# One-hot keys and normalization reciprocals in a PSUM strip, 2 KB table runs, and the group checks at turns 10 to 17

## The edit

Before each comparison a small VectorE copy puts the 112 x 8 keys into columns 416 to 431 of PSUM tile `p_m[1]`, and the comparison reads them there, with the node numbers still in SBUF. The reciprocal of the deviation is written to the same tile, and the normalization becomes a scalar_tensor_tensor that reads it as a broadcast tensor. The host lays x out so that dense loads and stores of both stages have 2 KB runs (those of the destination stage had 256-byte runs), and lays out padded keys and source columns, so that the memsets, a permutation and two turns on TensorE go; a permutation of the gather indices comes in at turn 9. The group checks move from turns 0, 3 and 5 to turns 10, 13 and 15.

```diff
+KEY_AT, RSTD_AT = 416, 448
-        def rows_of(table, side, k):
-            at = table[STEP * 2 * k:STEP * (2 * k + 2), :]
-            if side == 0:
-                return at.rearrange("(b p t) d -> p b (t d)", b=2, p=P)
-            return at.rearrange("(s p) d -> p s d", p=P)
+        def rows_of(table, k):
+            return table[STEP * 2 * k:STEP * (2 * k + 2), :].rearrange("(b p t) d -> p b (t d)", b=2, p=P)
...
-            v.memset(node_i[:, :], PAD).then_inc(s_pad, 1)
...
-            dve.wait_ge(s_src, 64)
-            permute(node_i, 7, 3)
+            dve.wait_ge(s_src, 16)
             encode()
...
+            def key_at(k):
+                return p_m[1][0:WP, KEY_AT + PER * (k % 2):KEY_AT + PER * (k % 2 + 1)]
+
+            def keys_to_psum(side, m):
+                k = BLOCKS * side + m
+                dve.wait_ge(win_in[k % WRING], win_count(k))
+                v.tensor_copy(key_at(k), win[k % WRING][0:WP, :, KEY]).then_inc(keys_up, 1)
...
-                dve.wait_ge(win_in[k % WRING], win_count(k))
+                dve.wait_ge(keys_up, k + 1)
                 v.scalar_tensor_tensor(hots[side][m % HRING][0:WP, :, :],
-                                       win[k % WRING][0:WP, :, KEY:KEY + 1].to_broadcast([WP, PER, UNIT]), -float(STEP * m),
+                                       key_at(k).unsqueeze(2).to_broadcast([WP, PER, UNIT]), -float(STEP * m),
                                        node_of[0:WP, :].rearrange("p (s n) -> p s n", n=UNIT), ALU.add, ALU.is_equal).then_inc(hot_ok, 1)
...
                 if valid(n - SRC_ADD):
                     add_dense(0, n - SRC_ADD)
+                if valid(n - SRC_HOT):
+                    keys_to_psum(0, n - SRC_HOT)
...
-                if n == 0:
-                    dst_group_starts()
                 if n == 1:
                     rows_above()
+                if n == 9:
+                    dve.wait_ge(s_dcols, 16)
+                    permute(gi[1], 3, 7)
+                    v.tensor_copy(rowmax[:, :], eps_t[:, :]).then_inc(s_drows, 1)
                 if n == 3:
                     group_starts()
+                if n == 10:
+                    dst_group_starts()
+                if n == 13:
+                    group_checks()
+                if n == 15:
                     v.reduce_sum(wrong1[:, :], wrong[:, :], AX.X).then_inc(s_wrong, 1)
-                if n == 5:
                     dve.wait_ge(s_wsum, 1)
-                    v.tensor_scalar(fast[:, :], p_u[0:1, COLS - 1:COLS], 0.0, None, ALU.is_equal).then_inc(s_fast, 1)
+                    v.tensor_scalar(fast[:, :], p_m[1][0:1, 0:1], 0.0, None, ALU.is_equal).then_inc(s_fast, 1)
...
-                    v.reciprocal(rstd[n % 2][:, :], sd[n % 2][:, :]).then_inc(rstd_ok, 1)
+                    up = p_m[1][:, RSTD_AT + BT * (n % 2):RSTD_AT + BT * (n % 2 + 1)]
+                    v.reciprocal(up, sd[n % 2][:, :]).then_inc(rstd_ok, 1)
                     dve.wait_ge(rstd_ok, n + 1)
                     for t in range(BT):
-                        last = v.tensor_scalar(hn[n % 2][:, t, :], xa[(BLOCKS + n) % XRING][:, t, :], mv[n % 2][:, t, 0:1], rstd[n % 2][:, t:t + 1],
-                                               ALU.subtract, ALU.mult)
+                        last = v.scalar_tensor_tensor(hn[n % 2][:, t, :], xa[(BLOCKS + n) % XRING][:, t, :], mv[n % 2][:, t, 0:1],
+                                                      up[:, t:t + 1].to_broadcast([P, D]), ALU.subtract, ALU.mult)
...
                 for n in range(BLOCKS + DST_ADD):
+                    if valid(n - DST_HOT):
+                        keys_to_psum(1, n - DST_HOT)
                     if valid(n):
                         moments(n)
...
-            pe.wait_ge(s_dplane, 1)
-            turn_columns(p_z[0], ds_f)
-            turn_columns(p_z[1], dn_f).then_inc(s_dturn, 1)
...
+    padded = _np.zeros((BLOCKS * STEP, D), _np.float32)
+    padded[:N] = laid['x']
+    laid['x'] = _np.ascontiguousarray(padded.reshape(BLOCKS, PER, P, D).transpose(0, 2, 1, 3)).reshape(BLOCKS * STEP, D)
```

More of the change, by code:

```diff
@@ L176, in build @@
         start_f = sb("start_f", [1, GROUPS])
+        near_f = sb("near_f", [1, GROUPS])
         wrong = sb("wrong", [P, 6])
@@ L182, in build @@
         source_i = sb("source_i", [P, BT], I32)
+        srow_a = sb("srow_a", [P, BT], I32)
+        srow_b = sb("srow_b", [P, BT], I32)
         stage_i = sb("stage_i", [P, BT], I32)
@@ L264, in build @@
         copied, keyed = sem("records_copied"), sem("keys_copied")
+        keys_up = sem("window_keys_in_psum")
         rec_out = several("rec_out", RRING)
@@ L346, in _ @@
         def _(sp):
[L347 to L354, removed]
+            sp.dma_start(node_i[:, :], src_keys).then_inc(s_src, 16)
+            sp.dma_start(dn_i[:, :], dst_lines).then_inc(s_dstl, 16)
             for to, of in ((0, 0), (1, 2), (2, 1)):
@@ L365, in _ @@
             sp.dma_start(wb_s[D:D + 1, :], as_row(b)).then_inc(s_w, 16)
-            sp.wait_ge(s_dpad, 1)
             full = E // COLS
-            for t, a in ((dn_i, dst), (ds_i, src)):
-                sp.dma_start(t[0:full, :], as_rows(a[0:full * COLS])).then_inc(s_dstl, 16)
-                sp.dma_start(t[full:full + 1, 0:E - full * COLS], as_row(a[full * COLS:E])).then_inc(s_dstl, 16)
+            sp.dma_start(dcol_i[:, :], dst_cols).then_inc(s_dstl, 16)
+            sp.dma_start(gi[1][:, :], src_cols).then_inc(s_dcols, 16)
             sp.dma_start(pair[0:full - 1, :], as_rows(dst[COLS - 1:COLS - 1 + (full - 1) * COLS])[:, 0:2]).then_inc(s_dstl, 16)
@@ L408, in load_dense @@
                     sp.wait_ge(added, BLOCKS * side + max(2 * k - 2, 0))
[L409 to L413, removed]
+                sp.dma_start(din[k % 2][:, :, :], rows_of(table, k)).then_inc(d_in[side][k % 2], 16)
             def store_dense(side, k, table):
                 sp.wait_ge(added, BLOCKS * side + 2 * k + 2)
-                sp.dma_start(rows_of(table, side, k), pair_rows(dout[k % ORING], side)).then_inc(d_out[side][k % ORING], 16)
+                sp.dma_start(rows_of(table, k), dout[k % ORING][:, :, :]).then_inc(d_out[side][k % ORING], 16)
             for k in range(2):
@@ L460, in step @@
                     def step(n):
[L461 to L466, removed]
+                        sp.dma_start(buf_rows(din[0]), looped_rows(table, n)).then_inc(g_dense_in[side], 16)
                         sp.wait_ge(g_dense_ok[side], n + 1)
@@ L488, in _ @@
                 sp.wait_ge(g_pad, 1)
[L489 to L494, removed]
+                sp.dma_start(node_i[:, :], dst_keys).then_inc(g_dst_in, 16)
                 sp.wait_ge(s_row, 4)
@@ L655, in _ @@
             s.copy(group_of[:, :], base_i[:, :]).then_inc(s_cast, 1)
-            act.wait_ge(s_dpad, 1)
-            act.wait_ge(s_dstl, 96)
+            act.wait_ge(s_dstl, 64)
             s.copy(dn_f[:, :], dn_i[:, :]).then_inc(s_dcast, 1)
-            s.copy(ds_f[:, :], ds_i[:, :]).then_inc(s_dplane, 1)
+            s.copy(rn[1][:, :], dcol_i[:, :]).then_inc(s_dplane, 1)
             act.wait_ge(s_dcast, 1)
@@ L672, in _ @@
             act.wait_ge(s_cast, 2)
[L674 to L677, removed]
             act.wait_ge(s_base, 1)
             for h, row in enumerate(p_s[1]):
-                last = s.copy(start_f[:, 400 * h:400 * (h + 1)], row[0:1, 0:400])
+                last = s.copy(near_f[:, 400 * h:400 * (h + 1)], row[0:1, 0:400])
             last.then_inc(s_near, 1)
@@ L869, in dst_group_starts, with group_checks @@
                 dve.wait_ge(s_cast, 2)
-                v.scalar_tensor_tensor(start_row[1][:, :], start_f[:, :], float(ROW), limit[:, :], ALU.mult, ALU.min)
-                v.scalar_tensor_tensor(over2[:, :], start_f[:, :], float(ROW), limit[:, :], ALU.mult, ALU.is_gt)
-                link(v.tensor_tensor(over[:, 0:LAST], start_f[:, 1:LAST + 1], start_f[:, 0:LAST], ALU.subtract))
+                v.scalar_tensor_tensor(start_row[1][:, :], near_f[:, :], float(ROW), limit[:, :], ALU.mult, ALU.min)
+                v.scalar_tensor_tensor(over2[:, :], near_f[:, :], float(ROW), limit[:, :], ALU.mult, ALU.is_gt)
+                link(v.tensor_tensor(over[:, 0:LAST], near_f[:, 1:LAST + 1], near_f[:, 0:LAST], ALU.subtract))
                 link(v.scalar_tensor_tensor(over[:, 0:LAST], over[:, 0:LAST], float(WP), over2[:, 0:LAST], ALU.is_gt, ALU.add))
                 link(v.reduce_sum(wrong[0:1, 1:2], over[:, 0:LAST], AX.X))
-                link(v.tensor_scalar(wrong[0:1, 5:6], start_f[:, LAST:LAST + 1], float(E), None, ALU.not_equal))
+                link(v.tensor_scalar(wrong[0:1, 5:6], near_f[:, LAST:LAST + 1], float(E), None, ALU.not_equal))
             def group_starts():
-                last = LAST
                 dve.wait_ge(s_near, 2)
                 v.scalar_tensor_tensor(start_row[0][:, :], start_f[:, :], float(ROW), limit[:, :], ALU.mult, ALU.min).then_inc(s_start, 1)
+            def group_checks():
+                last = LAST
```

(52 more changed lines are left out.)

26 lines of the change are left out of this document (8 added, 18 removed).

## The program it belongs to

```python
h0 = relu(layernorm(x))                      # the first layer reads only its number of rows
s    = segment_sum(edge_attr, src, N)        # 32 columns
mx   = segment_max(edge_attr, src, N)        # 0 where a node has no edge
mean = s / max(count, 1)
h = relu(concat([s, mx, mean, u[0]]) @ W1 + b1)
x = x + h @ W2 + b2
h = relu(layernorm(x))
x = x + relu(segment_sum(h[src], dst, N) @ W.T + b)
```

## The kernel as it stood

| | before |
|---|---|
| median of 3 runs | 1318.56 us |
| profiled execution, its own time | 1316.21 us |
| its span in the trace | 1314.3 us |
| VectorE (DVE) busy | 1028.1 us, 78% |
| TensorE (PE) busy | 990.4 us, 75% |
| GpSimd (POOL) busy | 825.9 us, 63% |
| ScalarE (ACT) busy | 281.7 us, 21% |
| DMA packets; of them under 512 B | 492905; 424121 |

### Profiler output for the unedited kernel

The page is one execution under the profiler, slowest core; times in us unless marked ns, Lnnn a source line. Parts: engine busy times, 40 slices in busy tenths (PEclk is TensorE's granted clock), DMA queues, the critical chain, the costliest instruction groups (busy, mean ns, idle before and its releaser), DMA issues. The chain is left out here.

```text
span 1314.3 us, 20596 instructions
## 1 busy us (share of the span) xinstructions
PE 990.4 (75%) x5826; PEld 778.5 (59%) x5826; DVE 1028.1 (78%) x2531; ACT 281.7 (21%) x683; POOL 825.9 (63%) x823
## 2 busy tenths in 40 slices
PE   0131036999999999999899724988888888878888
PEld 0010023777677677777677613776667677766767
DVE  8888988898898899989889434676676767776675
ACT  0451041222222222222222111111111111111110
POOL 3000056777777777777775077777777777777760
PEclk9995556898899899999989856888888978898989
DMA  1000023788888888888888675898888989899877
GB/s 48 0 0 0 1 57 80 176 221 212 194 231 214 210 218 231 213 219 218 206 203 220 173 131 120 179 201 190 191 194 186 198 182 197 193 203 206 191 164 159
DMA packets 492905, 217.96 MB, mean 166 GB/s; under 512 B 424121, under 2 KB 455837, under 8 KB 492787
## 3 DMA queue, kind: packets, MB, share of 16 engines
q1 hardware_dynamic: 357442, 134.88, 43.0%
q10 hardware_dynamic: 110256, 62.42, 18.1%
q0 software_dynamic: 25088, 19.32, 8.9%
HBM read 136.97 MB, written 79.45 MB: 165 GB/s over the span
## 5 line engine op out<-in xcount | busy, mean ns | idle before, releaser
L572 POOL DMA_INDIRECT xa<-in_edge_attr_dram,gi x392 | 410.1, 1046 | 240.9 <-ACT gi L735 112.7
L591 POOL DMA_INDIRECT xa<-node_table,gi x392 | 400.4, 1021 | 156.9 <-issue 149.6
L1189 DVE BATCH_NORM_STATS2 stat<-xa 128x6 f32<-128x64 f32 x392 | 59.0, 213 | 168.3 <-DMA xa<-node_table,gi 168.2
L715 ACT ACTIVATE hid<-p_z,bias_z 128x512 f32<-128x512 f32 x98 | 113.4, 1157 | 259.9 <-issue 233.7
L1422 PE MATMUL p_g<-ident,hn 128*128 128x128 f32 x196 | 47.8, 332 | 118.7 <-DVE hn L1202 118.4
L1381 PE MATMUL p_m<-w_s,hid 128*128 128x64 f32 x784 | 112.1, 289 | 29.5 <-ACT hid L715 29.0
L1124 DVE SCALAR_TENSOR_TENSOR oneh<-win,node_of 112x1024 f32<-112x1024 f32 x98 | 121.1, 1235 | 5.2 <-DMA win<-records 5.2
L1124 DVE SCALAR_TENSOR_TENSOR shared<-win,node_of 112x1024 f32<-112x1024 f32 x98 | 117.1, 1195 | 9.9 <-DMA win<-records 5.7
L768 ACT ACTIVATE sd<-mv,eps_t 128x4 f32<-128x4 f32 x98 | 29.2, 298 | 445.1 <-DVE mv L1194 411.5
L1113 DVE TENSOR_TENSOR_SCAN feats<-c_rows,feats,p_g 32x512 f32<-32x512 f32 x97 | 123.3, 1271 | 1.4
L1111 DVE TENSOR_TENSOR_SCAN feats<-c_rows,feats,p_g 64x512 f32<-64x512 f32 x97 | 122.4, 1262 | 0.0
(11 more groups left out here) (260 smaller groups left out, 1500.5 us busy)
## 6 DMA issues: line engine op xcount, KB each, us to landing
win<-records SPq DMA_DIRECT2D x980, 28.9 KB
records<-rec ACTq DMA_DIRECT2D x196, 132.0 KB
node_table<-dout SPq DMA_DIRECT2D x49, 512.0 KB
din<-in_x_dram SPq DMA_DIRECT2D x48, 512.0 KB
din<-node_table SPq DMA_DIRECT2D x43, 512.0 KB
out_dram<-dout SPq DMA_DIRECT2D x43, 512.0 KB
c_rows<-rows_src ACTq DMA_DIRECT2D x141, 128.0 KB
win<-records ACTq DMA_DIRECT2D x588, 28.9 KB
```

Source lines behind the costliest of these rows:

```text
L572: g.indirect_dma_start(out=xa[n % XRING][:, t, 0:FE], out_offset=None, in_=edge_attr, in_offset=bass.IndirectOffsetOnAxis(ap=gi[0][:, BT * ...
L591: g.indirect_dma_start(out=xa[k % XRING][:, t, :], out_offset=None, in_=T, in_offset=bass.IndirectOffsetOnAxis(ap=gi[1][:, BT * n + t:BT * ...
L715: s.activation(hid[n % 2][:, :].rearrange("p (t n) -> p n t", n=P), p_z[n % 2][:, :].rearrange("p (n t) -> p n t", t=BT), ACT.Relu, bias=b ...
```

## Timing with the edit

New time over old: 0.9594, so faster.

The changed kernel takes 1261.05 us (median of 4 runs, 1258.13 to 1264.97), against 1319.64 us for the kernel before (1310.59 to 1320.81). The ratio is 0.9594 with a 95% interval of 0.955 to 0.9639. The profiled execution took 1261.67 us, with a span of 1259.8 us.

A forecast was written before the change was run, and what follows sets the result against it. GpSimd's issue of 392 indirect gathers per stage was taken to set the rate of both long stages. Gains of 27 + 27 + 2 + 4 + 4 = 64 us gave 1255 us, 8 times in 10 between 1236 and 1280 us.

The forecast's parts named there:

- The reasoning from single rows: Both long stages: gathers of 1.2 to 2.0 us each start while a one-hot comparison runs on VectorE; most take 0.95.
- Source stage: 27 us: Source stage: gain counted with keys in PSUM, as VectorE and GpSimd both then stand at about 5.0 us a turn.
- 4 us more at its start: Before turn 4: moved checks, about 9 us of VectorE work, free some 4 us while GpSimd still waits.
- 39 us of excess gather time: Source stage: 392 gathers, each 0.10 us too long, an excess that should go with keys in PSUM.
- Destination stage: 27 us: Destination stage: VectorE is busy 139 of 200 us, so the key copy is free; 27 us gained.
- 30 us of excess gather time: Destination stage: 392 gathers, each 0.076 us too long, an excess that should go with keys in PSUM.
- DMA and drain: 2 us: Drain: 2 KB runs lower the DMA share of 0.89; gathers never waited for it, so perhaps 2 us.
- Start: 3.7 us: Kernel start: the permutation of node_i leaves VectorE's chain (5.49 to 9.2 us), 3.7 us gained.
- The counter-case: Source stage: PSUM operands add 0.7 us a turn, VectorE limits at 5.7 us, ending at 1350 us; slower given 0.02.

The follow-up runs named there:

- the SBUF copy alone: The kernel before with only the key copy added, into a strip in SBUF, the comparison still reading two SBUF tensors: 1320.3 us, ratio 1.0052.

## Review

### Why the prediction was right

The forecast was 1255 us, between 1236 and 1280; the kernel took 1261.05 us, 58.6 us less than before where 64 were expected. Between the two profiled executions the difference is 54.5 us, since that of the kernel before lay 3.4 us under its median and that of the changed one 0.6 us above. So the terms below add up to 54.5, and that the medians come closer to 64 is chance.

**The cause.** The one-hot comparison read two tensors from SBUF, the keys and the node numbers, and held off each GpSimd gather that came up while it ran; reading the keys from PSUM ends that. With the key copy and the PSUM read put into the old kernel alone, it took 1254.85 us against 1315.33 us for the old kernel on the same chip (ratio 0.9559), and with the strip moved to SBUF in the changed kernel it took 1305.29 us. The mean gather fell from 1046 to 957 ns in the source stage and from 1021 to 944 ns in the destination stage. Both stages are paced by GpSimd, so that is time: 23.8 us and 30.5 us from first to last gather. The reasoning from single rows, gathers of up to 2.0 us beside a comparison and of 0.94 us elsewhere, held. One of these rows proved nothing: the gather of 776.32 us was named as not stretched by the normalization of 776.34, but it had started before it, and a gather that starts before a comparison is not stretched by that either (1050.49 us, below). That the normalization hardly matters was shown only with the old one put back: a mean of 946 ns, 1010 ns at the longest. An added instruction settled it: 0.68 us long with two SBUF inputs it raised the mean gather from 944 to 983 ns, the same one with an input from PSUM left it at 944.

**Source stage: 27 us, and 4 us more at its start, forecast; 23.8 us measured for both.** That VectorE and GpSimd would both stand near 5.0 us a turn was right: from 300 to 500 us the changed kernel issues 160 gathers, 40 turns, with VectorE busy 195.6 us. Of the 39 us of excess gather time the forecast held back 12 because VectorE would be full. The size was about right, the place was not: in the steady stretch GpSimd runs at its own full pace of 1.25 us a gather. All gathers together took 35 us less, and GpSimd's waits for VectorE's scans rose by 13.3 us, from 10.7 to 24.0, of which 10.4 us came before 300 us, while the pipeline fills and the checks and the permutation run.

The step that failed is the 4 us for moving the group checks away from turns 0, 3 and 5. At the start VectorE waits for TensorE anyway, up to 4.4 us at a time, and the checks hid there. At turns 9 to 15 it has hardly a wait left to hide them in, and they held gathers off as well. With the checks back in their old place the first and last source gather lay 506.1 us apart instead of 513.6, and the waits for scans were 16.9 us instead of 24.0; the median of 1256.46 us is not apart from 1261.05, so a gain of 4 us by the move is not to be seen, and a loss is likely but not proven. The permutation that came in at turn 9 had no price in the forecast; GpSimd waited 2.2 us right behind it. The same checks and permutation put into VectorE's waits of turns 1 to 6 made the kernel take 1249.25 us, against 1262.7 us for the changed kernel beside it, and put behind the last scan they made it take 1254.5 us, 0.9512 of the kernel before, where the changed kernel takes 0.9594.

**Destination stage: 27 us forecast, 30.5 us measured.** All of the 30 us of excess gather time arrived, since VectorE had room; holding back 3 us was needless caution.

**DMA and drain: 2 us forecast, nothing measured.** The 2 KB runs lowered the DMA share (0.80 against 0.93 from 900 to 1150 us with 256-byte runs put back), but with those runs the kernel took 1262.48 us, the same. The drain did not get shorter either: after the last destination gather the changed kernel needs 40.8 us, 1.5 more than before, and between the stages 0.5 more.

**Start: 3.7 us forecast, 2.2 us measured.** The permutation left the chain, but the first use of the keys starts at 6.3 us where the permutation had started at 5.5 us: the two instructions that prepare the sign table before it took 1.24 and 1.45 us, not 0.95 and 0.91. Why they ran longer was not tried.

**The counter-case.** The way to 1350 us was that comparison and normalization run longer from PSUM, by 0.7 us a turn. Its price was too high by the forecast's own rows: the source stage, to which the 0.7 us were charged, has no normalization, and the shorter gathers of the destination stage, where VectorE had room, were left out. The comparison stayed at 1195 ns in the destination stage, and four normalizations take 0.86 us, not 0.98. With the old normalization the kernel took 1261.26 us, so this part neither helps nor harms.

### What to carry to other kernels

When GpSimd's DMA issue paces a stage, look for single issues longer than the median and see which VectorE instruction runs beside each; a maximum of twice the median with an unmoved median is the sign. Moving one small operand of that instruction to PSUM can be enough, if the copy is small beside it. Once an engine is full, housekeeping belongs into the waits it has while the pipeline fills, not to where the loop runs steadily; behind the last turn it did as well here. When a change has many parts, run the main one alone, since here the rest brought nothing that can be measured.

### What the runs showed of the hardware that was not expected

- Only a gather that starts after the comparison is held off. In the destination stage of the old kernel exactly 50 gathers are longer than 1.0 us. All start inside a comparison (one 0.01 us before it), and each is longer by what was left of the comparison, less 0.11 to 0.14 us. The 70 that overlap a comparison but started 0.04 us or more before it took 0.96 us at most, and the comparisons beside them are not longer:

```profile
1050.49 0.95 POOL L591 DMA_INDIRECT xa<-node_table,gi  x1 [0.30 <-issue]
...
1050.55 1.20 DVE L1124 SCALAR_TENSOR_TENSOR shared<-win,node_of 112x1024 f32<-112x1024 f32 x1
```

- A GpSimd copy from SBUF to SBUF holds VectorE up, which a gather does not. Near the end of the old kernel's source stage one comparison of 98 took 2.06 us, where the median is 1.22; it had started 0.11 us after two such copies began, and the copies took 3.07 us together, where in the changed kernel they take 2.13:

```profile
715.61 3.07 POOL L602 COPY shared<-ident 32x1024 f32<-32x1024 f32 x2 [4.22 <-issue]
...
715.72 2.06 DVE L1124 SCALAR_TENSOR_TENSOR oneh<-win,node_of 112x1024 f32<-112x1024 f32 x1
```

  In the changed kernel no comparison runs beside the copies, but a 128x128 addition of two SBUF tensors at 690.88 us does, and takes 0.60 us, not 0.28.
- The number of partitions does not protect: a check on one partition, 1x784 in 0.96 us with two SBUF inputs, made a gather take 1.69 us.
- A plain f32 copy with one SBUF input holds GpSimd's gathers off too: 128x512 in 0.42 us, single gathers up to 1225 ns and a mean of 960 ns where it is 944 ns without. Counting SBUF inputs would have called it harmless.
- The hold-off follows the length of the instruction. The comparison of 1.19 us made gathers of up to 2.0 us, the addition of 0.68 us up to 1.49 us, the copy of 0.42 us up to 1.23 us. Single-input instructions of 128x64 in the old normalization hardly show: a mean of 946 ns, 1010 ns at the longest.
- With the comparison still holding gathers off, the other parts of the change were worth 1.3% (0.992 of the kernel before against 1.0052 with the SBUF copy alone); without the hold-off they brought nothing (1262.7 us with them, 1254.85 us without, with overlapping intervals). Why they help only in the first case is not settled.
